# GpSimd's index ramps behind the first attention, and its weight passes split between the queries' casts

**Profiler page.** The page is one execution under the profiler, slowest core; times in us unless marked ns, Lnnn a source line. Parts: engine busy times, 40 slices in busy tenths (PEclk is TensorE's granted clock), DMA queues, the critical chain, the costliest instruction groups (busy, mean ns, idle before and its releaser), DMA issues.

```text
span 845.8 us, 16256 instructions
## 1 busy us (share of the span) xinstructions
PE 637.5 (75%) x5592; PEld 486.1 (57%) x5593; DVE 538.9 (64%) x1171; ACT 413.1 (49%) x645; POOL 195.9 (23%) x205
## 2 busy tenths in 40 slices
PE   4258777895799960089668998898998795369996
PEld 4246656674444420078556676676776573269995
DVE  8648767557633899945356677777676663535553
ACT  8336848463544996434146455555554542012221
POOL 2063838300000993000000100101101000035663
PEclk9669999998799985589888999999999996569999
DMA  8810000000000000000660000000000032023330
GB/s 220 235 22 3 2 2 3 2 2 1 1 0 0 0 0 0 0 1 0 243 204 1 14 14 2 12 12 0 0 0 25 1 125 76 25 63 99 103 96 27
DMA packets 28661, 34.58 MB, mean 41 GB/s; under 512 B 6130, under 2 KB 23796, under 8 KB 28484
## 3 DMA queue, kind: packets, MB, share of 16 engines
q1 hardware_dynamic: 25668, 25.79, 10.2%
q0 software_dynamic: 2944, 8.13, 3.1%
HBM read 25.72 MB, written 7.47 MB: 39 GB/s over the span
## 4 chain that ended last, share of the span: by engine, by line
PE 51%; DVE 24%; issue 7%; ACT 6%; POOL 6%; SPq 4%; DMA 1%; DVEq 1%; ACTq 0%; POOLq 0%
PE PS L1955 6%; PE PS L2197 5%; PE PS L1990 5%; PE PS L2207 5%; DVE negm L1566 4%; PE PS L2029 4%; PE PS L2111 3%; PE PS L2097 2%; PE PS L2085 2%; PE PS L2059 2%; PE PS L2099 2%; DVE arena L1383 2%; PE PS L1832 2%; PE PS L2044 1%; DVE neg L1227 1%
## 5 line engine op out<-in xcount | busy, mean ns | idle before, releaser
L1566 DVE TENSOR_REDUCE negm<-PS 128x2 f32<-128x512 f32 x128 | 86.6, 685 | 13.6 <-PE PS L2085 13.3
L1955 PE MATMUL PS<-zT,wspace 128*128 (+1 forms) x192 | 84.8, 604 | 2.8 <-DVE zT L1364 2.8
L637 POOL TENSOR_SCALAR sig<-sig 128x512 f32<-128x512 f32 x24 | 47.6, 1984 | 119.9 <-ACT sig L933 118.1
L1023 ACT ACTIVATE pt_more<-PS 128x512 f32<-128x512 f32 x64 | 38.1, 597 | 59.8 <-PE PS L2099 58.9
L2097 PE MATMUL PS<-arena 96*128 96x256 bf16 x256 | 64.8, 279 | 2.6 <-ACT sig L1023 1.8
L1955 PEld LDWEIGHTS PS<-zT,wspace 128*128 128x128 f32 x192 | 37.1, 194 | 49.2 <-issue 40.4
L2099 PE MATMUL PS<-sig,select_row 96*128 96x256 bf16 x256 | 64.5, 278 | 0.0
L843 ACT ACTIVATE sig<-PS 128x512 f32<-128x512 f32 x64 | 38.4, 600 | 44.5 <-PE PS L1884 44.5
L2085 PE MATMUL PS<-arena 96*128 96x256 bf16 x256 | 49.8, 278 | 10.6 <-DVE negm L1566 8.5
L1227 DVE TENSOR_REDUCE neg<-PS 128x4 f32<-128x512 f32 x64 | 43.8, 684 | 21.4 <-PE PS L1852 21.2
L1832 PE MATMUL PS<-identb,wspace 128*96 128x128 bf16 x352 | 27.8, 237 | 36.2 <-POOL wspace L618 13.6
(11 more groups left out here) (297 smaller groups left out, 1634.4 us busy)
## 6 DMA issues: line engine op xcount, KB each, us to landing
arena<-in_L_ffn_W_dram SPq DMA_DIRECT2D x2, 4096.0 KB, 20.9
zT<-in_ctx_dram SPq DMA_DIRECT2D x4, 512.0 KB, 9.5
X<-in_x_dram SPq DMA_DIRECT2D x4, 512.0 KB, 10.2
rows_zx<-X SPq DMA_DIRECT2D x4, 512.0 KB, 3.7
rows_zx<-zT SPq DMA_DIRECT2D x4, 512.0 KB, 3.0
arena<-work SPq DMA_DIRECT2D x4, 400.0 KB
sig<-in_ctx_dram SPq DMA_DIRECT2D x4, 256.0 KB, 2.7
work<-in_ctx_dram SPq DMA_DIRECT2D x4, 256.0 KB, 2.7
```

The source lines that it names most:

```text
L637: pool.tensor_scalar(sg, sg, 65535.0 / 65536.0, ROUND16, ALU.min, ALU.add).then_inc(n_ready, 1)
L1566: dve.tensor_reduce(negm[:, :, h], s_bank[h % 2], AX.X, ALU.max, negate=True).then_inc(max_done, 1)
L1955: ins = pe.matmul(PS[:, f, :], wT[:, k, P * f:P * f + P], zT[:, k, ds(cc * CH, CH)], start=(k == 0), stop=(k == KD - 1))
```

**Starting point.**

| what | value |
| --- | --- |
| median of 3 runs | 853.57 us (851.24 to 854.62) |
| profiled execution, its own time | 847.58 us |
| its span | 845.8 us, mean granted TensorE clock 0.891 |
| TensorE matmul busy | 637.5 us (75%) |
| VectorE busy | 538.9 us (64%) |
| ScalarE busy | 413.1 us (49%) |
| GpSimd busy | 195.9 us (23%), 205 instructions |
| the four passes of a weight chunk (L595, L597, L599, L601) | mean 1155, 739, 719 and 1180 ns, 8 of each |
| a query's cast (L564), a key's four instructions (L612 to L618) | about 0.63 us; 0.84, 0.68, 0.64, 0.69 us |
| VectorE's block maximum of a weight quarter (L1310), 4 of them | 1.34 us |

**Task.**

```python
x = x + _L0_xattn_ref(_layernorm(x), ctx, ctx)      # 2048 rows; each row attends over its own 16 heads of 16, causal mask
x = x + _L0_ffn_ref(_layernorm(x), w_gate, w_up, w_down)
x = x + _L1_xattn_ref(_layernorm(x), ctx, ctx, Wq, ...)
x = x + _L1_ffn_ref(_layernorm(x), W1, b1, W2, b2, Wr, br)   # 8 experts, one by argmax per row

def lpbq_dequant(w):                                # the three weights of _L0_ffn
    wb = w.reshape(O, I // 32, 32)
    s = jnp.maximum(jnp.max(jnp.abs(wb), axis=-1, keepdims=True) / 7., 1e-12)
    wq = jnp.clip(jnp.round(wb / s), -8., 7.) * s
```

**Change tried.** The wait for the DMA that writes `zero` out, and the three ramps behind it, move from ahead of the key and query units to behind the last weight pass. The 32 passes over the weights are the same instructions in the same order, but they are dealt out by a table: in each of the last two preparations 1 pass follows the first query's cast, 3 the second's, 1 the third's and 7 the fourth's; 8 follow at the end.

```diff
@@ -576,29 +576,27 @@
             g.wait()
 
 
-            pool.wait_ge(zero_out, 16)
-            pool.iota(iota_r, [[1, P]], base=0, channel_multiplier=0, allow_small_or_imprecise_dtypes=True)
-            pool.iota(iota_t, [[1, T]], base=0, channel_multiplier=0, allow_small_or_imprecise_dtypes=True)
-            pool.iota(iota_p, [[0, 1]], base=0, channel_multiplier=1, allow_small_or_imprecise_dtypes=True)\
-                .then_inc(iota_ready, 1)
-
-
             wq = Count(pool, pool_w)
             GC = NQ // 8
 
-            def weight_chunk(k):
-
-                if k == 0:
-                    pool.wait_ge(scale_set, 1)
-                chunk = raw[:, GC * k:GC * k + GC, :]
-                each = [v[:, GC * k:GC * k + GC].unsqueeze(2).broadcast_to((P, GC, QB)) for v in (winv, wscale)]
-                wq.mark(pool.tensor_tensor(chunk, chunk, each[0], ALU.mult))
-                wq.wait()
-                wq.mark(pool.tensor_scalar(chunk, chunk, MAGIC, 1.0, ALU.add, ALU.mult))
-                wq.wait()
-                wq.mark(pool.tensor_scalar(chunk, chunk, -MAGIC, 1.0, ALU.add, ALU.mult))
-                wq.wait()
-                pool.tensor_tensor(chunk, chunk, each[1], ALU.mult).then_inc(w_ready, 1)
+            def weight_steps(first, last):
+
+                for n in range(first, last):
+                    k = n // 4
+                    chunk = raw[:, GC * k:GC * k + GC, :]
+                    each = [v[:, GC * k:GC * k + GC].unsqueeze(2).broadcast_to((P, GC, QB)) for v in (winv, wscale)]
+                    if n == 0:
+                        pool.wait_ge(scale_set, 1)
+                    if n % 4:
+                        wq.wait()
+                    if n % 4 == 0:
+                        wq.mark(pool.tensor_tensor(chunk, chunk, each[0], ALU.mult))
+                    elif n % 4 == 1:
+                        wq.mark(pool.tensor_scalar(chunk, chunk, MAGIC, 1.0, ALU.add, ALU.mult))
+                    elif n % 4 == 2:
+                        wq.mark(pool.tensor_scalar(chunk, chunk, -MAGIC, 1.0, ALU.add, ALU.mult))
+                    else:
+                        pool.tensor_tensor(chunk, chunk, each[1], ALU.mult).then_inc(w_ready, 1)
 
             ks = Count(pool, k_step)
 
@@ -618,16 +616,24 @@
                 pool.tensor_tensor(part(u, "low")[:, :, 0, :], rest_, part(u, "mid")[:, :, 0, :], ALU.subtract)\
                     .then_inc(k_ready, 1)
 
+            STEPS = {1: 1, 3: 4, 5: 5, 7: 12}
             for sn in range(1, NS):
                 for u in ORDER:
                     if u % 2 == 0:
                         key_parts0(8 * sn + u)
                     else:
                         query_mid(8 * sn + u)
-                        if sn > 1 and u < 7:
-                            weight_chunk(3 * (sn - 2) + u // 2)
-            weight_chunk(6)
-            weight_chunk(7)
+                        if sn > 1:
+                            done = 12 * (sn - 2)
+                            weight_steps(done + STEPS.get(u - 2, 0), done + STEPS[u])
+            weight_steps(24, 32)
+
+            pool.wait_ge(zero_out, 16)
+            pool.iota(iota_r, [[1, P]], base=0, channel_multiplier=0, allow_small_or_imprecise_dtypes=True)
+            pool.iota(iota_t, [[1, T]], base=0, channel_multiplier=0, allow_small_or_imprecise_dtypes=True)
+            pool.iota(iota_p, [[0, 1]], base=0, channel_multiplier=1, allow_small_or_imprecise_dtypes=True)\
+                .then_inc(iota_ready, 1)
+
 
             def sixteen(cc, f):
```

**Outcome.** The kernel now needs 2.8% less time.

The changed kernel took 827.65 us (median of 4 runs, 826.20 to 828.86) against 852.40 us (median of 4, 849.75 to 854.62) for the kernel before on the same chip: 24.75 us less, with a ratio of 0.9724 (95% interval 0.9695 to 0.9752). The quotient of the two medians, 0.971, lies in that interval. On another chip the same two kernels gave 826.08 and 850.34 us, ratio 0.9722 (0.9691 to 0.9754).

What follows compares the result with a forecast made beforehand. The first attention was taken as bound by a chain through TensorE, VectorE and GpSimd, held up by GpSimd in two places. Gains of 12.6 + 10 = 22.6 us gave 831 us from 853.6, 8 times in 10 between 825 and 839.

Steps and rivals of the forecast that it cites:

- The first hold: Ahead of stage 1's first keys: GpSimd's wait for the zero rows stalls TensorE 13.6 us; moved, 12.6 us net gain.
- The 1 us given back: First stage: GpSimd's earlier work beside VectorE's would stretch VectorE's instructions, taking about 1 us off the 13.6 us.
- Stretched subtractions: Two later preparations: VectorE's subtractions, slowed beside weight passes, would lose perhaps 1 us less in each.
- The second hold: Two later preparations: casts behind weight-pass chunks make VectorE wait, 8.0 us; with less stretching, about 10 us gain.
- No new wait: Passes moved later: they delay only keys needed some 20 us later and end about 10 us before the weights' transposes.
- Nothing behind the attention: After the first attention: nothing hangs on absolute time, so the whole gain should reach the end.
- The rival of a lower clock over the whole kernel: Denser early TensorE work gets 4% less clock later, costing 26 us, about 857 us; any slower result had chance 0.02.
- The sum: Whole kernel: 12.6 and 10 us make 22.6 us less, from 853.6 to 831 us.

**Why the prediction was right, and which terms were off.**

In what follows a preparation is the work of TensorE, VectorE, ScalarE and GpSimd that makes and transposes the keys and queries of the next stage of the first attention; there are three. Its length is taken from the first to the last of VectorE's eight copies of transposed units.

**The main cause.** Two holds of GpSimd in the first attention went: its wait for the DMA of the zero rows ahead of the first keys, and the weight passes between the queries' casts. Moving the ramps and their wait alone gave 14.1 us (ratio 0.9825), dealing out the weight passes alone gave 7.9 us (0.9897), and both together 24.75 us on one chip (852.4 to 827.65 us) and 24.3 us on a second (850.3 to 826.1). By the ratios the parts add up (1.75% and 1.03% against 2.76 to 2.78%), by the medians they fall 2.3 to 2.8 us short. That is within the intervals of some 3 us each, so a small share that needs both is neither shown nor excluded.

**The first hold: mechanism right, size too small.** The prediction said that GpSimd stands idle for the DMA of the zero rows, that TensorE therefore stands 13.6 us at the first keys of stage 1, and that this goes when the ramps move. It does: GpSimd makes the keys from 21.7 us on, and the copy behind TensorE's first transposes comes at 39.2 us and not at 53.0. That it is the wait, and not the ramps or their place, was shown by issuing that DMA earlier in the kernel before and nothing else: the wait ended 8.8 us earlier and the copy came 8.8 us earlier. The size was read from one execution. In three traces of kernels with the wait in front TensorE stood 13.6, 14.6 and 16.3 us, so the one read was the shortest. In the trace with 16.3 us the rows landed at 50.4 us and not 47.6, and the attention ended 2.7 us later. Both kernels were traced a second time on one chip; there that copy starts at 55.77 before and 39.43 us after, which makes 16.3 us for this term against the 13.6 of the sum. The first pair of traces has 13.8. This is the term that was sized too small, by up to 2.7 us.

**The 1 us given back beside it: the wrong mechanism.** The prediction took off 1 us because GpSimd's keys would now run beside VectorE's work and stretch it. The keys now run from 21.7 to 27.7 us, behind VectorE's last subtraction of the first stage (20.60 us), beside its statistics and block maxima, and those kept their length: four statistics took 1.40 us before and 1.39 after, and the last block maximum ahead of the first transposes starts at 36.24 us in both first traces. What was given back came with the clock. The first preparation took 23.6 us at a granted clock of 0.86 against 22.95 at 0.89 in the second pair of traces, and 25.1 at 0.81 against 23.0 at 0.89 in the first pair. Whether its earlier start itself lowers the clock is not shown.

**Stretched subtractions cost nothing on the path.** The Trainium skill, GPSIMD Engine Reference, section 8 (Key points), says that GpSimd shares its SBUF interfaces with VectorE and contends with instructions that have two SBUF inputs. The traces agree for the two-input subtraction: 0.42 us alone, 1.37 us beside a weight pass. But with all passes put behind the casts the four subtractions of preparation 2 fell from 1.37, 0.88, 0.89 and 0.64 us to 0.80, 0.42, 0.41 and 0.41, and preparations 2 and 3 still took 21.0 us, as with the passes between the casts (21.1 and 21.0): VectorE then waits for TensorE.

**The second hold: the waits right, the 2 us beside them misread.** The prediction had 8.0 us for VectorE's waits for casts and 2 us for less stretching, 10 us in all. In the traces preparation 2 fell from 25.0 to 21.1 us and preparation 3 from 26.5 to 21.0 us, 9.3 us together. The waits of 1.60 and 2.39 us, 4.0 us per preparation, are gone in both, and they are all that preparation 2 gained (3.8 us). The other 1.3 to 1.5 us are not stretching, by the paragraph above, but clock in preparation 3: before, its last 5.3 us, right behind the wait for the fourth cast, ran at a granted clock of 0.69 (0.71 in a second trace); after, all of it ran at 1.00. Preparation 2 can lose the same: with the DMA of the zero rows issued earlier and all else as before it took 26.5 us, with its last 5.7 us at 0.70. With the waits in place the clock fell there in all four traces of preparation 3 and in one of four of preparation 2; with the waits gone it fell in none of eight. Why it mostly stayed at 1.00 in preparation 2 is open.

**No new wait: right, with less margin than forecast.** Moved passes held up neither the next keys nor the weights' transposes, even with all twelve of a preparation behind its last cast (824.5 us, ratio 0.9703, the same as the full change). The last pass ended at 142.0 us, 8.5 us ahead of the first transposes of the weights it prepares; the prediction had about 10. With twelve passes behind the last cast 4.8 us were left. The maxima over the loaded weights, now asked for 14 us earlier, did not wait for their loads, but in the trace of the ramps moved alone the first one waited 0.15 us: the loads land only just in time.

**Nothing behind the attention: right.** From the end of the attention to the last write 630.3 and 630.5 us were measured before, 632.3 and 630.8 us after. In the 632.3 us two stretches ran at a lower granted clock than before (0.82 against 0.86, and 0.91 against 0.96). The rival of a lower clock over the whole kernel (857 us) did not come about: mean granted clock 0.889 and 0.891 before, 0.892 and 0.894 after.

**The sum.** In the second pair of traces: 16.34 (first hold) - 0.67 (preparation 1) + 3.83 + 5.32 (preparations 2, 3) + 0.49 (behind them) = 25.31 us at the end of the attention, 24.9 us in span, 24.3 us in the medians. Predicted were 22.6 us, as 12.6 and 10. The first hold less what preparation 1 gave back came to 15.7 us and not 12.6 here (11.6 in the first pair of traces), the second to 9.15 us and not 10. That the sum came within 2 us owes something to these misses pointing opposite ways.

**What to carry to other kernels.**

An in-order engine's wait for something needed much later holds up all that stands behind it: look for the longest wait whose releaser is far from the instructions that follow, and put it last. Work that is needed late belongs behind the last instruction that somebody is waiting for, not between them; once it was there, its exact place made no difference here as long as the next user was not reached. A wait that ends with the landing of a DMA in a busy queue had a different length in each execution here (TensorE stood 13.6, 14.6 and 16.3 us behind it), so size it from more than one trace.

**What the runs showed of the hardware.**

- The same 256 KB write landed 6.7 us after its issue at the end of the start-up's DMAs and 17.1 us after an issue 19 us earlier, among them: the landing moved by 8.8 us for 19.2 us of earlier issue. The load of 768 KB issued 0.9 us after it landed first (22.5 + 13.8 = 36.3 us against 21.6 + 17.1 = 38.7). By the Trainium skill, DMA: Bandwidth & Descriptors, section "Two DMAs through the same engine are not ordered", the end of a later transfer does not tell that an earlier one's writes are done; the trace agrees with that.
- The landing of the write at the queue's end differed between executions of one program by 2.7 us (47.6 and 50.4 us), and 2.7 us stood in the span (845.8 and 848.6 us). Issue to landing took 6.7 and 7.0 us; the issue came 2.4 us later, 2.1 us of it in one issue instruction of an earlier load, which took 5.08 and not 3.02 us.
- TensorE's granted clock differed at the same instructions from execution to execution: the first preparation of the next stage's keys and queries took 22.2 us at 0.93 and 25.1 us at 0.81 with the same instructions up to there. In a trace of the kernel with only the ramps and their wait moved, the part behind the attention took 637.1 us against 630.3: 532 matmuls from 624 to 700 us took 76.0 us at a granted clock of 0.83, and the 532 at the same place of the kernel before 69.4 us at 0.95. That one execution took 840.8 us, the other four 833.3 to 835.8.
